# One-hot columns of an edge sort: their index row read from SBUF, half of the value columns made on ScalarE

## The chip, the cores and the metric

The kernel runs on one core of a Trainium2 chip. A core has TensorE (PE, matmuls; "PEld" is its weight load), VectorE (DVE), ScalarE (ACT), GpSimd (POOL) and SyncE (SP, which only issues DMAs here). The engines run their own instruction streams in order and meet at semaphores. SBUF is the on-chip memory, PSUM the eight banks that PE writes. The metric is the time of one execution in microseconds.

## The reference, cut to what matters

3125 nodes with 256 features and 50000 edges. A layer norm, then a graph step and a linear-attention mix that are added, then a mixture of 16 experts:

```
xn  = layernorm(x)
x   = x + gnn(xn, (src, dst)) + mix(xn)
x   = x + ffn(layernorm(x))

gnn:  msgs = mlp(xn[col]);  agg = segment_sum(msgs, row, num_segments=3125);  return mlp(xn + agg)
      (row = src, col = dst)
mix:  q, k, v = split(xn @ Wqkv.T + b);  kn, qn = normalised k, q per head
      kv_mod = einsum('bhni,bhnj,bhne->bhije', kn, kn, v1 / N)      # all pairs of k features
      kv     = einsum('bhnd,bhne->bhde', kn, v1 / N)
      y      = 0.5 * (qn, qn, kv_mod) + scale^2 * (qn, kv) + scale^4 * sum(v1 / N);  y / y[..., 0]
```

The segment sum asks for the edges in order of their source node. The kernel sorts them itself, and the change lies in that sort.

## The kernel before

The nodes lie as 125 partitions x 25 tiles. The kernel runs these stages:

1. **Front pass** (to 184 us): per tile a transpose, the first MLP on PE and ACT, and q, k, v. Meanwhile DVE encodes the edges. For each edge it works out a bucket (the tile of its source), a slot in the sorted order, and two numbers whose product carries both ends of the edge in its exponent, sign and mantissa: `pow_loc` (a power of two from the source's place in its tile) and `val_dst` (from the destination, `encode`, L1056 to L1067).
2. **The sort's columns and the k loop** (184 to 520 us), the stage of this change. The sorted list is a 128 x 416 matrix in bank 4, built as a sum of 400 outer products. Column n of the edges (125 edges, one for each partition) gives two one-hots: `hot_q`, 416 wide, bf16, which has `pow_loc` where an index row equals `slot_q`; and `hot_d`, 128 wide, f16, which has `val_dst` where an index row equals `slot_r`. PE multiplies them, `hot_d` as the weights (L1665). DVE makes both in `columns` (L1130 to L1137). The index row is `iota_q`, an f16 tile in SBUF, of which DVE puts a copy into bank 7 (L1110); both one-hots read the copy, `iota_ps` (L448). Eight pairs of buffers are used in turn, so DVE may be eight columns ahead of PE (`col_mm`).
   The columns of batches 0 and 1 (16 each) come first; DVE's norm step (L1143 to L1146), on which POOL's first k features wait, stands between the two halves of batch 1. Then 25 tiles of the k loop: POOL forms normalised k (`kd`, L668, L669), adds a bias to x (L671), sums v (L677), and makes eight products of all pairs of k features, one for each head, 125 x 512 (`pairs`, L682). ACT copies rows (`k_rows`, L849, L854). DVE makes the 16 columns of batch t + 2 and, among them, three operations for the squares of k (L1158 reads one SBUF tensor, L1161 and L1167 read two). PE multiplies the rows (L1676), eight columns, the products of four heads (L1683), eight more columns, four more heads, and the squares (L1688). POOL may overwrite `pairs` of a half only when PE has used it (`head_mm`), so PE's columns stand ahead of POOL's next products. The order on each engine is written out by hand; `sum_tiles` runs tile 0, a loop of two tiles a turn, and the last ones. The last two tiles have no columns.
3. DVE decodes the sorted list (L1189 to L1197); POOL gathers messages by indirect DMA, PE sums them by source while it and ACT work on q (to about 1170 us).
4. The second MLP, routing, the experts and the output.

`at(i, tiles)` tells whether tile i is one of those named. `step` issues an instruction and waits for it; `chain.add` issues it and counts it. `wait_ge(sem, n)` stops an engine until the count is reached.

Of the kernel before, what the change touches and what calls it, by code (L numbers as in the profile page):

```python
# [5 lines left out]
F32 = mybir.dt.float32  # L6
F16 = mybir.dt.float16
# [9 lines left out]
P, T = 125, 25  # L17
# [67 lines left out]
class Semaphores:  # L85


    def __init__(self, sem):
# [43 lines left out]
        self.col_hot_ok = sem("col_hot_ok")  # L132
        self.col_mm = sem("col_mm")
# [89 lines left out]
def program(nc, x, src, dst, gnn_w1, gnn_b1, gnn_w2, gnn_b2, Wqkv, bqkv, Wproj, bproj, temperature,  # L223
            gate_w, gate_b, ffn_w1, ffn_b1, ffn_w2, ffn_b2, gamma, beta, out):
    ctx = ExitStack()
    with ctx:
# [145 lines left out]
        col_hot = [(b.take([NQ], BF16, parts=P), b.take([128], F16, parts=P)) for _ in range(8)]  # L372
        slot_bits, slot_low, slot_exp, slot_odd, slot_high = [big[:, sorting + NQ * k:sorting + NQ * (k + 1)].bitcast(I32)
# [73 lines left out]

        iota_ps = bank[7][:, 0:NQ // 2].bitcast(F16)  # L448
# [311 lines left out]
        def _(act):  # L760
# [83 lines left out]

            def k_rows(t, turn):
# [5 lines left out]
                if not at(t, (0, 1)):  # L851
# [4 lines left out]
                               ACT.Copy).then_inc(s.v_row_ok, 1)  # L856

            sum_tiles(act, k_rows)
# [156 lines left out]
        def _(dve):  # L1015
            chain = Chain(dve, s.dve_chain)
            def step(ins):
                chain.add(ins)
                chain.wait()
# [36 lines left out]
            def encode():  # L1056
# [6 lines left out]
                step(dve.tensor_scalar(even, rest, 1024.0, None, ALU.is_ge))  # L1063
                step(dve.scalar_tensor_tensor(frac, even, -1024.0, rest, ALU.mult, ALU.add))
                chain.add(dve.scalar_tensor_tensor(rest, even, 1.0, high, ALU.add, ALU.mult))
                step(dve.tensor_scalar(frac, frac, 1.0 / 1024.0, 1.0, ALU.mult, ALU.add))
                step(dve.tensor_tensor(val_dst, frac, rest, ALU.mult))  # L1067
# [42 lines left out]
            chain.add(dve.tensor_copy(bank[7][:, 0:NQ // 2], iota_q.bitcast(F32)))  # L1110
# [17 lines left out]
            step(dve.scalar_tensor_tensor(slot_r, slot_q, -float(SLOT), pos, ALU.mult, ALU.add))  # L1128

            def columns(i, which):  # L1130
                for c in which:
# [4 lines left out]
                    dve.tensor_scalar(hot_q, iota_ps[0:P, :], col(slot_q), col(pow_loc), ALU.is_equal, ALU.mult)  # L1136
                    dve.tensor_scalar(hot_d, iota_ps[0:P, 0:128], col(slot_r), col(val_dst), ALU.is_equal, ALU.mult).then_inc(s.col_hot_ok, 1)  # L1137
# [45 lines left out]
            step(dve.tensor_copy(ends, bank[5][0:NB, 0:1]))  # L1183
            dve.tensor_scalar(past_end, iota_q[0:NB, :], ends, None, ALU.is_ge).then_inc(s.sort_rows_ok, 1)
            dve.wait_ge(s.sort_mm, 3)
            dve.tensor_scalar(edge_bucket, bank[5][0:1, 0:NQ], float(NB - 1), None, ALU.min)
# [398 lines left out]
        def _(pe):  # L1585
# [66 lines left out]
            for g in range(2, T // G):  # L1652
                front(g)
            pe.wait_ge(s.m_evac, T)
            pe.wait_ge(s.qkv_evac, T)
            pe.wait_ge(s.sort_rows_ok, 2)
            mm(bank[5][0:NB, 0:1], tri_in, n_col, start=True, stop=True).then_inc(s.sort_mm, 1)
# [361 lines left out]
```

## Time and profile before

| | |
|---|---|
| Runs | 1667.97 us median of 3 (1665.27 to 1673.26) |
| Profiled execution | 1667.97 us, span 1666.3 us |
| Granted clock of PE, mean | 0.833 |
| PE busy | 1172.9 us, 70% |
| DVE busy | 988.4 us, 59% |
| POOL busy | 1031.6 us, 62% |
| ACT busy | 390.9 us, 23% |

The span runs from the first instruction to the last. The busy shares are means over stages with different limits. Line numbers are those of the kernel before.

### The profile page before, as it was taken

The page shows a single profiled execution, that of the slowest core. Times are in us where ns is not written, and L with a number is a line of the kernel's source. Part 1 is how long each engine was busy: PE and PEld are TensorE (multiplying, and loading weights), DVE is VectorE, ACT ScalarE, POOL GpSimd, SP SyncE. Part 2 cuts the span into 40 slices and gives each one's busy share as a digit, 9 for nine tenths or more (in the row PEclk, how much of TensorE's full clock was granted, in tenths as well). Part 3 has the DMA queues.
Part 4 walks back from the last instruction along what each step waited for, and adds up shares of the span by engine and source line. Part 5 has one row for each costly group of instructions (what it writes and reads, how often), then busy time and mean ns, then how long its engine had stood idle before and what let it go on. Part 6 is the DMA issues. An engine that isn't in the chain of part 4 may idle for free.

```text
span 1666.3 us, 25740 instructions
## 1 busy us (share of the span) xinstructions
PE 1172.9 (70%) x6968; PEld 769.2 (46%) x6969; DVE 988.4 (59%) x2315; ACT 390.9 (23%) x1035; POOL 1031.6 (62%) x1165
## 2 busy tenths in 40 slices
PE   3889777788785467666666666756789279999910
PEld 2656423232232234433344333433478269999900
DVE  5994599999995354444545444444535733333356
ACT  1556300000000122221222222222234013333312
POOL 3697689989998666556656656555500237765525
PEclk9989787777876778787788877888799589999965
DMA  5001000000002444344444434445546132222283
GB/s 143 29 28 35 27 1 0 0 0 0 0 1 67 121 125 125 113 123 115 121 123 116 125 113 144 142 119 144 110 147 221 41 104 70 70 72 70 67 210 107
DMA packets 57119, 145.11 MB, mean 87 GB/s; under 512 B 11117, under 2 KB 24909, under 8 KB 56944
## 3 DMA queue, kind: packets, MB, share of 16 engines
q0 software_dynamic: 33488, 101.80, 21.2%
q1 hardware_dynamic: 23584, 42.74, 8.7%
q8 instruction: 23, 0.38, 0.1%
q14 instruction: 24, 0.20, 0.0%
HBM read 124.91 MB, written 19.59 MB: 87 GB/s over the span
## 4 chain that ended last, share of the span: by engine, by line
PE 44%; DVE 22%; another core or an unknown queue 10%; issue 10%; DVEq 4%; POOL 3%; DMA 3%; ACT 2%; SPq 1%; POOLq 0%; ACTq 0%
PE bank L1719 8%; PE bank L1965 7%; PE bank L1976 7%; DVE node_buf L1219 4%; DVE big L1136 3%; DVE big L1137 3%; PE bank L1665 2%; PE bank L1683 2%; PE bank L1780 2%; DVE big L1273 2%; POOL big L622 2%; PE bank L1760 2%; PE bank L1624 2%; PE bank L1879 2%
## 5 line engine op out<-in xcount | busy, mean ns | idle before, releaser
L705 POOL DMA_INDIRECT big<-msg_rows,big x416 | 405.0, 974 | 268.4 <-issue 88.7
L1219 DVE TENSOR_TENSOR node_buf<-node_buf,bank 125x256 f32 x416 | 174.0, 418 | 364.5 <-PE bank L1719 168.3
L682 POOL TENSOR_TENSOR big<-big 125x512 f32<-125x512 f32 x200 | 233.9, 1201 | 29.1 <-PE bank L1683 29.1
L1719 PE MATMUL bank<-big 128*128 128x256 bf16 x1248 | 199.8, 302 | 36.3 <-DVE node_buf L1219 21.5
L1136 DVE TENSOR_SCALAR big<-bank,big 125x416 bf16<-125x416 f16 x400 | 191.5, 479 | 41.3 <-PE bank L1665 41.3
L1665 PE MATMUL bank<-big 125*128 125x416 bf16 x400 | 129.3, 383 | 71.4 <-DVE big L1137 66.0
L1719 PEld LDWEIGHTS bank<-big 128*128 128x128 bf16 x1248 | 122.5, 107 | 105.5 <-issue 43.6
L898 ACT ACTIVATE big<-bank 128x500 f32<-128x500 f32 (+1 forms) x208 | 108.0, 571 | 193.6 <-remote 149.4
L1760 PE MATMUL bank<-big 128*128 128x250 f32 (+1 forms) x52 | 27.8, 633 | 147.7 <-DVE big L1273 137.9
L1137 DVE TENSOR_SCALAR big<-bank,big 125x128 f16<-125x128 f16 x400 | 131.4, 328 | 0.0
L992 ACT ACTIVATE mid<-bank,const 128x128 f32<-128x128 f32 x256 | 73.2, 368 | 207.3 <-PE bank L1965 194.2
L1976 PE MATMUL bank<-big,mid 128*128 x512 | 121.1, 380 | 0.0
L1665 PEld LDWEIGHTS bank<-big 125*128 125x128 f16 x400 | 40.6, 102 | 174.0 <-DVE big L1137 158.9
L745 POOL DMA_INDIRECT moe_rows<-mid,const x64 | 71.5, 1117 | 76.8 <-DVE mid L1516 73.2
L1976 PEld LDWEIGHTS bank<-big,mid 128*128 128x128 f32 x512 | 92.3, 190 | 10.2 <-issue 0.3
L1780 PE MATMUL bank<-big 128*32 128x250 f32 (+1 forms) x832 | 86.6, 442 | 6.0 <-issue 5.3
L1760 PEld LDWEIGHTS bank<-big 128*128 128x128 f32 x52 | 11.8, 283 | 158.0 <-DVE big L1273 147.4
L1772 PE MATMUL bank<-big,const 96*128 96x250 bf16 (+1 forms) x416 | 68.4, 292 | 20.2 <-ACT big L898 17.5
L1516 DVE TENSOR_TENSOR mid<-bank,node_buf 128x256 f32<-128x256 f32 x64 | 27.2, 425 | 90.8 <-PE bank L1976 74.3
L736 POOL DMA_INDIRECT mid<-xn_rows,const x64 | 63.5, 993 | 27.7 <-issue 12.2
L849 ACT ACTIVATE big<-big 125x256 f32<-125x256 f32 x25 | 10.6, 423 | 297.8 <-POOL big L669 297.8
L1624 PE MATMUL bank<-mid,big 128*125 128x384 f32 x200 | 76.9, 508 | 0.0
(294 smaller groups left out, 2200.9 us busy)
## 6 DMA issues: line engine op xcount, KB each, us to landing
big<-L_ffn_w SPq DMA_DIRECT2D x32, 512.0 KB
big<-msg_rows,big POOLq DMA_INDIRECT x416
big<-moe_rows SPq DMA_DIRECT2D x10, 560.0 KB
msg_rows<-big SPq DMA_DIRECT2D x25, 187.5 KB
xn_rows<-mid POOLq DMA_DIRECT2D x5, 625.0 KB, 5.9
x_buf<-x SPq DMA_DIRECT2D x5, 560.0 KB
big<-xn_rows SPq DMA_DIRECT2D x5, 560.0 KB
out<-big SPq DMA_DIRECT2D x5, 560.0 KB
```

Of the source, the lines that this page charges most:

```text
L682: pool.tensor_tensor(pairs[:, h, :].rearrange("p (d i) -> p d i", i=DH), k[:, h, 0:DH].unsqueeze(1).broadcast_to([P, 16, DH]), windows(k[: ...
L705: pool.indirect_dma_start(msgs[k], None, msg_rows, bass.IndirectOffsetOnAxis(idx_ring[:, half, k:k + 1], 0)).then_inc(msgs_in[k], 16)
L898: act.activation(q_pairs[:, c % 2, 2 * b:2 * b + 2, 0:P * tiles], bview(2 + b, 2, P * tiles), ACT.Square).then_inc(s.q_pairs_ok, 1)
L1136: dve.tensor_scalar(hot_q, iota_ps[0:P, :], col(slot_q), col(pow_loc), ALU.is_equal, ALU.mult)
L1137: dve.tensor_scalar(hot_d, iota_ps[0:P, 0:128], col(slot_r), col(val_dst), ALU.is_equal, ALU.mult).then_inc(s.col_hot_ok, 1)
L1219: dve.tensor_tensor(rows, rows, agg_ps[2 * half + j][0:P, :], ALU.add).then_inc(s.agg_add, 1)
L1624: mm(bank[5 + half][0:P, 0:384], xnT[:, j, k, :], wqkvT[:, k, 384 * half:384 * half + 384], start=k == 0, stop=False)
L1665: mm(bank[4][:, 0:NQ], hot_d, hot_q, skip_group_check=True, **group).then_inc(s.col_mm, 1)
L1719: last = mm(agg_ps[k % 4], hot_src[:, turn, k, :], msgs[slot][:, D * i:D * i + D], start=i == 0, stop=i == 2, skip_group_check=True)
L1780: last = mm(bank[g][32 * h:32 * h + 32, 0:P * tiles], kv[:, g, c, 32 * h:32 * h + 32], q_pairs[:, c % 2, h, 0:P * tiles], start=False, sto ...
L1965: last = mm(bview(2 + j % 2, 4, 128)[:, f, :], w1_turn[j % 2][:, FF * k + 128 * f:FF * k + 128 * f + 128], tokT[:, j % 2, k, :], start=k = ...
L1976: last = mm(bank[6 + j % 2][:, 0:D], hidT[:, j % 2, c, :], w[:, D * c:D * c + D], start=c == 0, stop=c == 3)
```

## The change

Four things change together.

- **Where the index row is read.** `iota_ps`, the copy in bank 7, is gone. Both one-hots on DVE read SBUF: `iota_q` and `iota_r`, both f16.
- **Who makes `hot_d`.** DVE makes it for even columns. For odd columns ACT makes it in two operations: the square of (index - slot_r) into a buffer `col_gap` of two, then relu(-val_dst x square + val_dst), which is val_dst where the square is 0 and 0 elsewhere, as the square is at least 1 there and val_dst is positive. For that the destination's sign moves from `val_dst` to `pow_loc` in `encode`, and two negated tensors are added, over the storage of src and dst. PE waits for ACT's count before odd columns. ACT's columns of batches 0 and 1 stand ahead of its first `k_rows`; those of batch t + 2 stand behind `k_rows(t)`.
- **Order on DVE.** `hot_d` is now made before `hot_q`.
- **Bank 7 in place of bank 5** for the two small matmuls that give the bucket of each group of slots; the first stands earlier on PE, ahead of two waits.

```diff
@@ program
+        col_gap = [b.take([128], F16, parts=P) for _ in range(2)]
+        neg_slot_r = src_i.bitcast(F32)
+        neg_val = dst_i.bitcast(F32)
...
-        iota_ps = bank[7][:, 0:NQ // 2].bitcast(F16)
@@ scalar
+            def columns(i, which):
+
+                def value(c):
+                    act.wait_ge(s.col_gap_ok, i * 8 + c // 2 + 1)
+                    act.activation(col_hot[c % 8][1], col_gap[c // 2 % 2], ACT.Relu, scale=neg_val[:, bass.ds(i * 16 + c, 1)],
+                                   bias=val_dst[:, bass.ds(i * 16 + c, 1)]).then_inc(s.col_val_ok, 1)
+
+                for c in which:
+                    if c >= 8 or not at(i, (0,)):
+                        act.wait_ge(s.col_mm, i * 16 + c - 7)
+                    if c >= 4 or not at(i, (0,)):
+                        act.wait_ge(s.col_val_ok, i * 8 + c // 2 - 1)
+                    act.activation(col_gap[c // 2 % 2], iota_r[0:P, :], ACT.Square,
+                                   bias=neg_slot_r[:, bass.ds(i * 16 + c, 1)]).then_inc(s.col_gap_ok, 1)
+                    if c > which[0]:
+                        value(c - 2)
+                value(which[-1])
+
             def k_rows(t, turn):
...
+                if not at(t, (T - 2, T - 1)):
+                    columns(t + 2, range(1, 16, 2))
+
+            act.wait_ge(s.sort_key_ok, 1)
+            columns(0, range(1, 16, 2))
+            columns(1, range(1, 16, 2))
             sum_tiles(act, k_rows)
@@ vector, encode
                 step(dve.tensor_scalar(even, rest, 1024.0, None, ALU.is_ge))
+                chain.add(dve.tensor_tensor(pow_loc, pow_loc, high, ALU.mult))
                 step(dve.scalar_tensor_tensor(frac, even, -1024.0, rest, ALU.mult, ALU.add))
-                chain.add(dve.scalar_tensor_tensor(rest, even, 1.0, high, ALU.add, ALU.mult))
                 step(dve.tensor_scalar(frac, frac, 1.0 / 1024.0, 1.0, ALU.mult, ALU.add))
-                step(dve.tensor_tensor(val_dst, frac, rest, ALU.mult))
+                step(dve.scalar_tensor_tensor(val_dst, even, 1.0, frac, ALU.add, ALU.mult))
+                step(dve.tensor_scalar(neg_val, val_dst, -1.0, None, ALU.mult))
@@ vector
-            chain.add(dve.tensor_copy(bank[7][:, 0:NQ // 2], iota_q.bitcast(F32)))
...
+            dve.tensor_scalar(neg_slot_r, slot_r, -1.0, None, ALU.mult).then_inc(s.sort_key_ok, 1)
...
                     if c >= 8 or not at(i, (0,)):
                         dve.wait_ge(s.col_mm, i * 16 + c - 7)
-                    dve.tensor_scalar(hot_q, iota_ps[0:P, :], col(slot_q), col(pow_loc), ALU.is_equal, ALU.mult)
-                    dve.tensor_scalar(hot_d, iota_ps[0:P, 0:128], col(slot_r), col(val_dst), ALU.is_equal, ALU.mult).then_inc(s.col_hot_ok, 1)
+                    if c % 2 == 0:
+                        dve.tensor_scalar(hot_d, iota_r[0:P, :], col(slot_r), col(val_dst), ALU.is_equal, ALU.mult)
+                    dve.tensor_scalar(hot_q, iota_q[0:P, :], col(slot_q), col(pow_loc), ALU.is_equal,
+                                      ALU.mult).then_inc(s.col_hot_ok, 1)
...
-            step(dve.tensor_copy(ends, bank[5][0:NB, 0:1]))
+            step(dve.tensor_copy(ends, bank[7][0:NB, 0:1]))
+            dve.wait_ge(s.col_gap_ok, EC // 2)
@@ tensor
+            pe.wait_ge(s.sort_rows_ok, 2)
+            pe.wait_ge(s.col_hot_ok, 1)
+            mm(bank[7][0:NB, 0:1], tri_in, n_col, start=True, stop=True).then_inc(s.sort_mm, 1)
             pe.wait_ge(s.m_evac, T)
             pe.wait_ge(s.qkv_evac, T)
-            pe.wait_ge(s.sort_rows_ok, 2)
-            mm(bank[5][0:NB, 0:1], tri_in, n_col, start=True, stop=True).then_inc(s.sort_mm, 1)
...
                     pe.wait_ge(s.col_hot_ok, i * 16 + c + 1)
+                    if c % 2:
+                        pe.wait_ge(s.col_val_ok, i * 8 + c // 2 + 1)
```

DVE in tile 0 of the k loop, before, from its reduction on (`bank` is the copy of the index row, `big` the one-hots and the k tiles):

```order
L1158 TENSOR_REDUCE big<-big 125x8
L1136 TENSOR_SCALAR big<-bank,big 125x416
L1137 TENSOR_SCALAR big<-bank,big 125x128
L1136 TENSOR_SCALAR big<-bank,big 125x416
L1137 TENSOR_SCALAR big<-bank,big 125x128
L1161 SCALAR_TENSOR_TENSOR big<-big 125x256
L1136 TENSOR_SCALAR big<-bank,big 125x416
L1137 TENSOR_SCALAR big<-bank,big 125x128
L1136 TENSOR_SCALAR big<-bank,big 125x416
L1137 TENSOR_SCALAR big<-bank,big 125x128
L1167 TENSOR_TENSOR big<-big 125x256
```

The same place with the change (`const` holds `iota_q` and `iota_r`; L1188, L1191 and L1197 are what L1158, L1161 and L1167 were):

```order
L1188 TENSOR_REDUCE big<-big 125x8
L1165 TENSOR_SCALAR big<-const,big 125x128
L1166 TENSOR_SCALAR big<-const,big 125x416 x2
L1191 SCALAR_TENSOR_TENSOR big<-big 125x256
L1165 TENSOR_SCALAR big<-const,big 125x128
L1166 TENSOR_SCALAR big<-const,big 125x416 x2
L1197 TENSOR_TENSOR big<-big 125x256
L1165 TENSOR_SCALAR big<-const,big 125x128
L1166 TENSOR_SCALAR big<-const,big 125x416 x2
```

Of each two columns DVE now makes three one-hots in place of four, all from `const`, and they stand around the same three operations for the squares.

ACT between the norm's roots and its first copies of k rows, before:

```order
L839 ACTIVATE big<-big 125x25x8
L840 ACTIVATE big<-big 125x25x8
L849 ACTIVATE big<-big 125x2x128
L854 ACTIVATE big<-big 125x2x128
L468 UNCONDITIONAL_BRANCH
```

And with the change (L861 is the square, L853 the relu, L843 and L844 the norm's roots):

```order
L843 ACTIVATE big<-big 125x25x8
L844 ACTIVATE big<-big 125x25x8
L861 ACTIVATE big<-const,big 125x128 x2
L853 ACTIVATE big<-big 125x128
L861 ACTIVATE big<-const,big 125x128
L853 ACTIVATE big<-big 125x128
L861 ACTIVATE big<-const,big 125x128
L853 ACTIVATE big<-big 125x128
```

Thirty-two such operations, for batches 0 and 1, now stand between the roots and the first `k_rows`; sixteen more stand behind the `k_rows` of each tile that has columns.

## Rows read from the trace of the kernel before

**Rows 1.** Windows, 251 to 491 us: busy us of each engine (instructions), clock, DMA share, GB/s.

```profile
251.00:491.00 240.00, 191.64 (x754) 72.61 (x747) 240.00 (x662) 13.87 (x38) 218.67 (x228) 0.79 0.00 0
```

**Rows 2.** Waits, 230 to 480 us: total us, times, longest.

```profile
PEld bank L1665 <- DVE big L1137: 114.8, 186, 1.3
...
POOL big L682 <- PE bank L1683: 22.5, 20, 1.8
```

**Rows 3.** Line L1167, 225 to 492 us: ns min/median/max, first and last start.

```profile
L1167 DVE TENSOR_TENSOR big<-big x22: 643/1198/1214, 225.6 to 492.0; 125x256 f32<-125x256 f32 x22
```

**Rows 4.** Timeline of DVE in the k stage: start us, us, engine, line, tiles.

```profile
302.21 0.48 DVE L1136 TENSOR_SCALAR big<-bank,big 125x416 bf16<-125x416 f16 x1
302.62 0.33 DVE L1137 TENSOR_SCALAR big<-bank,big 125x128 f16<-125x128 f16 x1
302.87 0.48 DVE L1136 TENSOR_SCALAR big<-bank,big 125x416 bf16<-125x416 f16 x1
...
311.70 0.95 DVE L1161 SCALAR_TENSOR_TENSOR big<-big 125x256 f32<-125x256 f32 x1
...
313.89 1.19 DVE L1167 TENSOR_TENSOR big<-big 125x256 f32<-125x256 f32 x1
```

**Rows 5.** Timeline of POOL: an undisturbed tile, then 314.76 in the loop.

```profile
200.78 8.99 POOL L682 TENSOR_TENSOR big<-big 125x512 f32<-125x512 f32 x8
...
209.72 0.62 POOL L668 TENSOR_TENSOR big<-big 125x256 f32 x1
...
211.34 0.64 POOL L677 TENSOR_TENSOR big<-big 125x256 f32<-125x256 f32 x1
...
314.76 0.80 POOL L668 TENSOR_TENSOR big<-big 125x256 f32 x1
```

**Rows 6.** Lines L1136 and L1137, whole span (columns as rows 3).

```profile
L1136 DVE TENSOR_SCALAR big<-bank,big x400: 473/478/494, 138.0 to 497.7; 125x416 bf16<-125x416 f16 x134
...
L1137 DVE TENSOR_SCALAR big<-bank,big x400: 323/328/336, 138.4 to 498.1; 125x128 f16<-125x128 f16 x134
```

**Rows 7.** Line L1116 (as rows 3), and its second five on DVE's timeline.

```profile
L1116 DVE TENSOR_SCALAR big<-big x25: 249/266/803, 66.1 to 122.9; 125x400 f16<-125x400 f16 x25
...
78.56 2.47 DVE L1116 TENSOR_SCALAR big<-big 125x400 f16<-125x400 f16 x5
```

**Rows 8.** Timelines of DVE, then of POOL, 504 to 513 us.

```profile
504.64 1.09 DVE L1190 TENSOR_SCALAR big<-big 128x416 int32<-128x416 int32 x1
505.65 0.79 DVE L1191 TENSOR_SCALAR big<-big 128x416 int32<-128x416 int32 x1
506.36 0.57 DVE L1192 TENSOR_SCALAR big<-big 128x416 int32<-128x416 int32 x1
...
505.45 0.75 POOL L668 TENSOR_TENSOR big<-big 125x256 f32<-125x256 f32 x1
506.16 0.54 POOL L669 TENSOR_TENSOR big<-big 125x128 f32<-125x128 f32 x1
```

**Rows 9.** Timeline of DVE, the one reader of iota_q in SBUF.

```profile
498.51 1.50 DVE L1184 TENSOR_SCALAR big<-const,big 25x416 f32<-25x416 f16 x1
```

**Rows 10.** Line L1041 (as rows 3).

```profile
L1041 DVE TENSOR_SCALAR node_buf<-x_buf,const x10: 399/740/933, 10.4 to 57.4; 125x256 f32<-125x256 f32 x10
```

**Rows 11.** Timeline of PE, the first tile's products.

```profile
214.09 1.94 PE L1683 MATMUL bank<-big 125*32 125x512 f32 x8
```

**Rows 12.** Timeline around the first columns: DVE, POOL, DVE.

```profile
184.56 0.49 DVE L1136 TENSOR_SCALAR big<-bank,big 125x416 bf16<-125x416 f16 x1 [41.25 <-PE bank L1665]
...
191.98 0.10 POOL L657 MEMSET const<- 128x1 f32 x1
...
195.04 0.36 DVE L1143 TENSOR_SCALAR big<-big 125x400 f32<-125x400 f32 x1
```

**Rows 13.** Groups by line and form: ACT's copy of 256 elements.

```profile
L849 ACT ACTIVATE big<-big 125x256 f32<-125x256 f32 x25 | 10.6, 423 | 297.8 <-POOL big L669 297.8
```

**Rows 14.** Timeline of PE, its wait for rows of group 1.

```profile
56.21 0.43 PE L1599 MATMUL bank<-const,node_buf 125*128 125x125 f32 x2 [1.79 <-DVE node_buf L1041]
```

**Rows 15.** Timeline of DVE, tile 0.

```profile
208.06 4.20 DVE L1161 SCALAR_TENSOR_TENSOR big<-big 125x256 f32<-125x256 f32 x1
```

More of the change, by code:

```diff
@@ L132, in __init__ @@
         self.col_hot_ok = sem("col_hot_ok")
+        self.col_gap_ok = sem("col_gap_ok")
+        self.col_val_ok = sem("col_val_ok")
+        self.sort_key_ok = sem("sort_key_ok")
         self.col_mm = sem("col_mm")
@@ L1182, in _ @@
             dve.wait_ge(s.sort_mm, 2)
-            step(dve.tensor_copy(ends, bank[5][0:NB, 0:1]))
+            step(dve.tensor_copy(ends, bank[7][0:NB, 0:1]))
+            dve.wait_ge(s.col_gap_ok, EC // 2)
             dve.tensor_scalar(past_end, iota_q[0:NB, :], ends, None, ALU.is_ge).then_inc(s.sort_rows_ok, 1)
             dve.wait_ge(s.sort_mm, 3)
-            dve.tensor_scalar(edge_bucket, bank[5][0:1, 0:NQ], float(NB - 1), None, ALU.min)
+            dve.tensor_scalar(edge_bucket, bank[7][0:1, 0:NQ], float(NB - 1), None, ALU.min)
             dve.wait_ge(s.col_mm, EC)
@@ L1694, in _ @@
             pe.wait_ge(s.sort_rows_ok, 3)
-            mm(bank[5][0:1, 0:NQ], ones[0:NB, 0:1], past_end, start=True, stop=True).then_inc(s.sort_mm, 1)
+            mm(bank[7][0:1, 0:NQ], ones[0:NB, 0:1], past_end, start=True, stop=True).then_inc(s.sort_mm, 1)
             k_tile(T - 2, 1)
```

## The prediction, made before the changed kernel was run

> **What bounds the kernel now.** I read the windows first. From 251 to 491 us, the middle of the k stage, VectorE (DVE) is busy 240.00 of 240.00 us, GpSimd (POOL) 218.67, TensorE (PE) 191.64, ScalarE (ACT) 13.87 [rows 1]. The waits of that stage say the same: PE's weight loads waited 186 times for DVE's L1137, POOL 20 times for PE's L1683, and DVE waits for nobody [rows 2]. A tile is one turn of the k loop, and L1167 runs once in each: its first start is at 225.6 and its last of 22 at 492.0, so a tile takes 266.4 / 21 = 12.68 us [rows 3]. In it DVE makes 16 columns at a pitch of 0.41 us for the 416-wide one-hot (302.21 to 302.62) and 0.25 for the 128-wide (302.62 to 302.87), 10.5 us, and the rest are L1158, L1161 and L1167 [rows 4]. POOL's twelve operations of a tile take 8.99 us for the eight products and 2.26 for the other four (209.72 to 211.98) where DVE leaves it alone, 11.25 us [rows 5]. So DVE is the bound and POOL stands 1.4 us behind it.
>
> **What the columns would cost if nothing else ran.** The two one-hots read PSUM now: 478 ns for 416 elements and 328 for 128 [rows 6], a slope of 150 / 288 = 0.52 ns an element. From SBUF, L1116 writes 400 elements of f16 from f16 in 249 ns at its shortest [rows 7]; the change gives the one-hots just such operands (f16 in SBUF, 16 bits out). I take half the slope, 0.26: the pitches become 0.41 - 0.11 = 0.30 and 0.25 - 0.03 = 0.22. The 128-wide one is dropped for odd columns. A tile's columns then cost 16 x 0.30 + 8 x 0.22 = 6.6 us in place of 10.5. By that alone DVE would cease to be the bound.
>
> **What SBUF costs beside POOL.** L1136 and L1137 keep their length whatever POOL does, 473 to 494 ns and 323 to 336 over 400 of each [rows 6]. Operations that L1116 stands for do: 249 ns at the shortest, 803 at the longest, and five of them took 2.47 us at 78.56 with POOL at work [rows 7]. The clearest place is 504 to 508 us: L1190 to L1193 read and write SBUF with one tensor input while POOL works without a pause. Each ends 0.23 us after a POOL operation ends (L1191 at 506.44, L668 at 506.20; L1192 at 506.93, L669 at 506.70), and between two ends of POOL exactly one DVE operation gets through, 0.57 to 1.09 us long, where half the slope of rows 6 gives about 0.3 [rows 8]. L1184 reads the very tile iota_q with a scalar for each partition, as the new columns do: 1.50 us for 416 elements [rows 9]. L1041, with two such scalars, has 399 ns at the shortest and 740 as median [rows 10]. In the k stage L1161 and L1167 already take 0.95 and 1.19 us, each to the end of a POOL operation, and POOL's next one grows from 0.62 to 0.80 [rows 4, 5]. So I count **one DVE operation of this kind for each POOL operation**, and freely only where POOL idles.
>
> Sum for a tile. DVE has 24 one-hots and L1161 and L1167, 26 operations of that kind; POOL has 12. POOL's 12 take 11.25 us, plus 2 x 0.19 for the two that DVE holds up today [rows 5], plus about 0.03 for each of the ten others: their holder streams 0.11 us or less, less than the 0.22 us that cost L668 0.13 (0.75 against 0.62) [rows 8, 5]; 11.9 us. In that time 12 of the 26 get through. The other 14 need an idle POOL, at a mean of 6.6 / 24 = 0.27 us: 3.8 us. The tile takes 11.9 + 3.8 = **15.7 us**. POOL does idle: it waits for PE's products L1683, which wait for the columns, and L1683 of four heads alone runs 1.94 us [rows 11] before POOL may go on. PE's own 191.64 / 240 x 12.68 = 10.1 us fits into 15.7, at a granted clock of 0.79 as before or somewhat lower. Bounds for the unknown, how often DVE gets in: two operations for each of POOL's would give some 12.5 to 13.5 us a tile; none at all 11.25 + 26 x 0.27 = 18.3. I take one, the figure of rows 8.
>
> The Trainium skill bears on this (SBUF — State Buffer, section Who interferes with whom): a DVE instruction in a two-port mode and a GpSimd instruction lock each other out for a whole instruction, and so does one with two SBUF inputs against a GpSimd read. The trace agrees in kind [rows 8]. Taken strictly, with nothing of either hidden, it gives the 18.3 us bound.
>
> **The sum over the kernel.**
> - k loop: 22 tiles x (15.7 - 12.68) = +66 us. The tile before them has 8 more columns to make; DVE gets its 12 operations for POOL's 12, and the rest and PE's 1.94 us come after: +2 us.
> - Its start. Today DVE has waited 41.25 us for PE's first column and runs through to L1143 at 195.04 [rows 12]. Odd columns now need two ACT operations each, and ACT comes to them only after POOL's L657 at 191.98. DVE may not pass column 23 until column 15 is multiplied, which is ACT's eighth value. An ACT operation on 256 elements is 0.42 us [rows 13]; for 128 elements, each square waiting for the relu issued right before it, I take a pitch of 0.35 (bounds 0.2 and 0.5): 192.1 + 16 x 0.35 = 197.7, and the last of DVE's columns behind it, so L1143 at about 198.5: **+3.5** (bounds +1 and +6).
> - ACT in the loop: 16 x 0.35 + 0.7 = 6.3 us a tile, at 0.5 still 8.7, on an engine that is busy 0.7 now (13.87 / 240 x 12.68) [rows 1]. Nothing, while the tile is longer than that. Its values come two columns behind its squares, inside the ring of eight. Its k_rows stand behind the columns now, and its wait there is for column 7 of the batch, multiplied before PE needs those rows.
> - Encoding: one 400-wide operation more on DVE ahead of the group-1 rows that PE already waited 1.79 us for [rows 14]: **+0.6** (0.4 to 0.9). The copy of iota_q to PSUM goes and the negated slot comes, both inside the 41.25 us.
> - Moving the 25x1 matmul forward and to bank 7: nothing. It waits for a DVE count that is finished over 40 us earlier. After the last column everything is as before.
>
> Total 66 + 2 + 3.5 + 0.6 = +72. The profiled execution took 1667.97 us with a span of 1666.3, and it is the median of the runs too: **1740 us**.
>
> **Rivals.**
> - *The new one-hots don't contend with POOL* (the compiler or the two scalars keep them in a slower, harmless form). For: L1136 is harmless and 2 elements a cycle may do without POOL's port. Against: rows 9 and 10. DVE needs at most 6.6 + 2.5 = 9.1 us, POOL becomes the bound at 218.67 / 240 x 12.68 = 11.6 to 12.0: 22 x -0.9 + 4 = -16, **1652 us**. This is the side on which it gets faster, and it decides from the point where fewer than about 12 operations a tile contend. Chance 0.13.
> - *Two get in for each POOL operation*, because the new ones stream only 0.11 us. For: of five L1116 in 2.47 us one slipped between [rows 7], but there POOL waits between its operations. 13 us a tile: 22 x 0.3 + 6 = +13, **1681 us**. Chance 0.07.
> - *POOL holds on*: L1161 at 208.06 took 4.20 us [rows 15], until POOL's L677 had ended at 211.98 [rows 5] and not only to the next end, in the only tile where POOL's products carry no waits. If the new ones meet that too, 18.3 us a tile: 22 x 5.6 + 6 = +129, **1797 us**. Chance 0.08. The skill's rule above would be this case.
> - The forecast: 0.72.
>
> **How the numbers follow.** A tile between 14.0 and 17.5 us gives 1668 + 22 x 1.3 + 6 = 1703 to 1668 + 22 x 4.8 + 6 = 1780. That is the likeliest case's own range. The whole range, 1690 to 1785, leaves out the faster rival and most of the two at the ends. Half a per cent (8 us) is what can be told from no change here. Faster 0.13; same 0.05 (part of the second rival); slower 0.82.
>
> **What would show it.** Right: DVE's 416-wide one-hot at some 0.35 us where POOL idles and 0.6 to 1.2 beside it, its mean above the 478 ns of today; POOL idle before its products 3 us or more a tile, released by PE's head products; 15 to 16.5 us between two starts of the k_diag product on DVE; ACT busy 5 to 7 us a tile and waited for by few; DVE's norm step (L1143 of before) starting at about 198.5 us. Wrong: one-hots of one length whatever POOL does, or two of them inside one POOL operation, or PE waiting for ACT's values in the loop.

## The result, and the profile after

The changed kernel takes 1748.45 us (median of 4 runs, 1746.91 to 1751.52) against 1667.62 us before: a ratio of 1.0482, 95% interval 1.0452 to 1.0512. The forecast was 1740 us. The profiled execution took 1741.06 us, 5.85 below the next of the five, with a span of 1739.3 us. The readings below are of it, so they account for the 73.1 us between the two profiled executions and not for the 80.8 between the medians.

The windows of the k stage (busy us of PE, PEld, DVE, ACT, POOL with their instructions, granted clock, DMA share, GB/s), to be held against [rows 1]:

```profile
251.00:491.00 240.00, 152.56 (x610) 54.07 (x606) 240.00 (x411) 105.81 (x277) 182.10 (x186) 0.73 0.00 0
```

DVE is still busy 240.00 of 240.00 us, but with 411 instructions in place of 662. POOL has fallen from 218.67 to 182.10 us, PE from 191.64 to 152.56, at a clock of 0.73 in place of 0.79. ACT has gone from 13.87 to 105.81. DVE does less and is busy all the same.

The waits of the stage, 230 to 540 us (total us, times, longest), against [rows 2]:

```profile
ACT big L861 <- PE bank L1699: 158.7, 77, 4.2
...
PE bank L1699 <- DVE big L1166: 108.8, 118, 1.8
POOL big L686 <- PE bank L1717: 76.9, 20, 3.9
...
PEld bank L1699 <- ACT big L853: 29.2, 34, 1.1
```

POOL waits 76.9 us in 20 turns for PE's head products, 3.8 us a tile, where it waited 22.5 in 20 turns before; PE waits for DVE's one-hots. ACT waits for PE far more than PE for ACT.

The period of a tile and the two one-hots (ns min/median/max, first and last start in us), against [rows 3, 6]:

```profile
L1197 DVE TENSOR_TENSOR big<-big x22: 1383/1388/1397, 234.6 to 565.9; 125x256 f32<-125x256 f32 x22
...
L1166 DVE TENSOR_SCALAR big<-const,big x400: 371/381/1345, 139.9 to 574.8; 125x416 bf16<-125x416 f16 x134
...
L1165 DVE TENSOR_SCALAR big<-const,big x200: 294/312/1162, 139.7 to 574.3; 125x128 f16<-125x128 f16 x100
```

From 234.6 to 565.9 are 21 tiles, so a tile takes 15.78 us in place of 12.68. The 416-wide one-hot takes 371 ns where it is left alone, less than the 478 of before, and up to 1345. In the k stage its mean is 687 ns (groups of 251 to 491 us: count, busy us, mean ns):

```profile
L1166 DVE TENSOR_SCALAR big<-const,big 125x416 bf16<-125x416 f16 x243 | 157.4, 687 | 0.0
```

One tile on DVE's timeline, then on POOL's (start us, us, engine, line, tiles, count; in brackets the idle time before and what ended it), against [rows 4, 5]:

```profile
332.22 0.63 DVE L1165 TENSOR_SCALAR big<-const,big 125x128 f16<-125x128 f16 x1
332.77 2.42 DVE L1166 TENSOR_SCALAR big<-const,big 125x416 bf16<-125x416 f16 x2
335.11 1.14 DVE L1165 TENSOR_SCALAR big<-const,big 125x128 f16<-125x128 f16 x1
336.17 1.57 DVE L1166 TENSOR_SCALAR big<-const,big 125x416 bf16<-125x416 f16 x2
337.67 0.30 DVE L1165 TENSOR_SCALAR big<-const,big 125x128 f16<-125x128 f16 x1
337.89 0.67 DVE L1166 TENSOR_SCALAR big<-const,big 125x416 bf16<-125x416 f16 x2
338.49 0.30 DVE L1165 TENSOR_SCALAR big<-const,big 125x128 f16<-125x128 f16 x1
...
341.60 1.15 DVE L1165 TENSOR_SCALAR big<-const,big 125x128 f16<-125x128 f16 x1
...
331.43 0.74 POOL L675 TENSOR_TENSOR x_buf<-x_buf,mid 125x256 f32 x1
332.14 0.66 POOL L681 TENSOR_TENSOR big<-big 125x256 f32<-125x256 f32 x1
332.76 4.56 POOL L686 TENSOR_TENSOR big<-big 125x512 f32<-125x512 f32 x4
341.20 4.93 POOL L686 TENSOR_TENSOR big<-big 125x512 f32<-125x512 f32 x4 [3.88 <-PE bank L1717]
```

Between 331 and 337.3 us POOL runs without a pause, and each of DVE's one-hots takes as long as a POOL operation: two in 2.42 us, one in 1.14. From 337.3 to 341.2 POOL is idle, and the same one-hots start 0.22 and 0.30 us apart (337.67, 337.89, 338.49). When POOL starts its products again at 341.20, the one at 341.60 takes 1.15 us. POOL's twelve take 11.9 us (4.93 + 2.4 + 4.56; the records overlap a little, so the four small ones count from start to start), as forecast; its idle time is 3.88.

### The profile page after: what moved, and what is told of

It is laid out like the page before. It is cut to its first block, busy times and chain, and to the rows that moved or that the text cites. A ratio compares the mean times of both kernels' runs of the same rounds, so it can differ in the third digit from the quotient of the medians.

```text
span 1739.3 us, 26789 instructions
## 1 busy us (share of the span) xinstructions
PE 1166.9 (67%) x6968; PEld 761.4 (44%) x6969; DVE 1056.0 (61%) x2116; ACT 544.3 (31%) x1435; POOL 1039.9 (60%) x1165
## 4 chain that ended last, share of the span: by engine, by line
PE 41%; DVE 25%; another core or an unknown queue 11%; issue 10%; POOL 4%; DMA 3%; DVEq 3%; ACT 2%; SPq 1%; POOLq 0%; ACTq 0%
DVE big L1166 7%; PE bank L1753 7%; PE bank L1999 7%; PE bank L2010 6%; DVE node_buf L1250 4%; PE bank L1699 3%; DVE big L1165 2%; DVE big L1304 2%; PE bank L1814 2%; PE bank L1717 2%; POOL big L626 2%; PE bank L1794 2%; PE bank L1655 1%; PE bank L1913 1%
## 5 line engine op out<-in xcount | busy, mean ns | idle before, releaser
L686 POOL TENSOR_TENSOR big<-big 125x512 f32<-125x512 f32 x200 | 240.1, 1230 | 92.5 <-PE bank L1717 92.5
L1166 DVE TENSOR_SCALAR big<-const,big 125x416 bf16<-125x416 f16 x400 | 253.8, 674 | 8.0 <-PE bank L1699 8.0
L1699 PE MATMUL bank<-big 125*128 125x416 bf16 x400 | 134.1, 415 | 150.2 <-DVE big L1166 135.4
L861 ACT ACTIVATE big<-const,big 125x128 f16<-125x128 f16 x200 | 80.0, 401 | 204.1 <-PE bank L1699 188.0
L1165 DVE TENSOR_SCALAR big<-const,big 125x128 f16<-125x128 f16 x200 | 116.4, 582 | 40.7 <-PE bank L1699 40.7
L853 ACT ACTIVATE big<-big 125x128 f16<-125x128 f16 x200 | 93.2, 478 | 0.0
```

Of the source, the lines that this page charges most:

```text
L686: pool.tensor_tensor(pairs[:, h, :].rearrange("p (d i) -> p d i", i=DH), k[:, h, 0:DH].unsqueeze(1).broadcast_to([P, 16, DH]), windows(k[: ...
L853: act.activation(col_hot[c % 8][1], col_gap[c // 2 % 2], ACT.Relu, scale=neg_val[:, bass.ds(i * 16 + c, 1)], bias=val_dst[:, bass.ds(i * 1 ...
L1165: dve.tensor_scalar(hot_d, iota_r[0:P, :], col(slot_r), col(val_dst), ALU.is_equal, ALU.mult)
L1166: dve.tensor_scalar(hot_q, iota_q[0:P, :], col(slot_q), col(pow_loc), ALU.is_equal, ALU.mult).then_inc(s.col_hot_ok, 1)
L1699: mm(bank[4][:, 0:NQ], hot_d, hot_q, skip_group_check=True, **group).then_inc(s.col_mm, 1)
```

## The experiments

Each run was timed beside the kernel before on its own chip; the medians of before lie between 1658.5 and 1669.65 us there, so runs are compared by their ratio. The theory throughout: of DVE's operations of the kind of the new one-hots, or with two SBUF inputs, one gets in for each POOL operation while POOL works, and they run freely only while POOL idles. N is the number of such operations in a tile, M that of POOL's. The tile of a run is the mean of 20, from the start of the k product in tile 2 to that in tile 22 of its trace. Most runs differ from the changed kernel; e2 and e7 differ from the kernel before.

**e1: the index row from PSUM again, ACT's half kept.** (N = 2.)

```diff
+        iota_ps = bank[7][:, 0:NQ // 2].bitcast(F16)
...
-                        dve.tensor_scalar(hot_d, iota_r[0:P, :], col(slot_r), col(val_dst), ALU.is_equal, ALU.mult)
-                    dve.tensor_scalar(hot_q, iota_q[0:P, :], col(slot_q), col(pow_loc), ALU.is_equal,
+                        dve.tensor_scalar(hot_d, iota_ps[0:P, 0:128], col(slot_r), col(val_dst), ALU.is_equal, ALU.mult)
+                    dve.tensor_scalar(hot_q, iota_ps[0:P, :], col(slot_q), col(pow_loc), ALU.is_equal,
```

As the copy takes bank 7 again, the two small matmuls go back to bank 5 and to their old place here, and so in e6, e8, e10, e11 and e12.

> The changed kernel with the index row read from PSUM again (and the small matmuls in bank 5 again); ACT's half of the value columns stays. Theory (each SBUF one-hot on DVE waits for one POOL operation): the contention goes, DVE needs 16 x 0.41 + 8 x 0.25 + 2.4 = 11 us a tile and POOL becomes the bound at 11.7 to 12.4 us a tile; the late start of about 6 us stays; about 1658 us (1650 to 1668). Rival (ACT's two operations and PE's wait for them are what costs): tiles stay at 15.8 us, 1748 us.

Ratio 0.9943 (0.9919 to 0.9967), 1662.01 us. The source of the index row (with the small matmuls' place) takes the change from 4.8% slower to 0.6% faster, with ACT's half kept: ACT's half isn't what costs the 4.8%. But a tile took 12.67 us on the mean, more than the 11.7 to 12.4 expected, and unevenly: most took 9.4 to 11.7 us, and those with a hold in them 17.2 to 21.7. (This execution, at 1669.91 us, was the second slowest of ten between 1652.14 and 1670.1; how many holds the others had was not seen.) Line L1194, the k temporary, which reads two SBUF tensors, and the timelines of one such place:

```profile
L1194 DVE SCALAR_TENSOR_TENSOR big<-big x25: 402/610/11294, 214.4 to 513.1; 125x256 f32<-125x256 f32 x25
...
244.08 11.28 DVE L1194 SCALAR_TENSOR_TENSOR big<-big 125x256 f32<-125x256 f32 x1
...
243.87 8.99 POOL L688 TENSOR_TENSOR big<-big 125x512 f32<-125x512 f32 x8
252.81 0.63 POOL L674 TENSOR_TENSOR big<-big 125x256 f32 x1
...
254.43 0.65 POOL L683 TENSOR_TENSOR big<-big 125x256 f32<-125x256 f32 x1
```

DVE stood for 11.28 us at one operation of 0.42 while twelve POOL operations went by, one behind the other; it got in when POOL stopped at 255.08. Four of the 25 in that execution were held so, 11.28 to 11.29 us each, and a fifth 8.19 us. The case of [rows 15] looks like the same thing: it lasted over six POOL operations.

**e2: the index row from SBUF, all on DVE.** (N = 34, M = 12.) The kernel before with the two sources changed and the copy to PSUM left out.

> The kernel before with nothing changed but the source of the index row: both one-hots read iota_q and iota_r in SBUF, all on DVE. Theory (one DVE operation with SBUF sources through for each POOL operation): 34 of the kind in a tile, 12 get through beside POOL's 11.9 us, 22 need an idle POOL at 0.26 us each, 5.7 us; 17.6 us a tile, +4.9 x 22 and some 3 for the first tile, about 1779 us (1765 to 1795), slower than the changed kernel. Rival (ACT is what costs): no slower than before, 1668 us or less, as DVE's one-hots alone are shorter. Rival (two get through for each): 24 beside POOL, 10 x 0.26 = 2.6, 14.5 us a tile, 1711 us.

Ratio 1.0689 (1.0658 to 1.0721), 1782.97 us; a tile took 17.56 us where 17.6 was expected. This shows the cause most directly: nothing but the source of the index row differs from the kernel before; the order of the one-hots and the place of the small matmuls are the old ones. Without ACT's help the change costs more, as ACT's half takes 8 operations a tile from DVE.

**e3: POOL's products in halves.** (N = 26, M = 20.) The changed kernel, same elements.

```diff
-                    pool.tensor_tensor(pairs[:, h, :].rearrange("p (d i) -> p d i", i=DH),
-                                       k[:, h, 0:DH].unsqueeze(1).broadcast_to([P, 16, DH]),
-                                       windows(k[:, h, 1:DH + 1], 16, 1), ALU.mult).then_inc(s.pairs_ok, 1)
+                    for half in range(2):
+                        last = pool.tensor_tensor(pairs[:, h, 256 * half:256 * half + 256].rearrange("p (d i) -> p d i", i=DH),
+                                                  k[:, h, 0:DH].unsqueeze(1).broadcast_to([P, 8, DH]),
+                                                  windows(k[:, h, 1 + 8 * half:DH + 1 + 8 * half], 8, 1), ALU.mult)
+                    last.then_inc(s.pairs_ok, 1)
```

> The changed kernel with each of POOL's eight products in two operations of half the size: the same elements, 20 POOL operations a tile in place of 12. Theory (one for each POOL operation): POOL's time grows by some 8 x 0.05 to 12.3 us, 20 of DVE's 26 get through beside it, 6 need 1.6 us; 13.9 us a tile in place of 15.8, about 1707 us (1695 to 1722). Rival (the two engines share the port by time, so that the sum of their work sets the tile): POOL's work is a little more, no gain, 1748 to 1765 us.

Ratio 1.0325 (1.0299 to 1.0351), 1724.5 us; a tile took 14.75 us on the mean, 13.0 and 16.5 in turn. The direction is that of the theory and against the sharing by time: cutting POOL's work into more pieces made the kernel faster. The size was off by 0.9 us a tile, and the rows say where:

```profile
344.73 5.42 POOL L687 TENSOR_TENSOR big<-big 125x256 f32<-125x256 f32 x8 [0.16 <-PE bank L1719]
...
352.56 5.22 POOL L687 TENSOR_TENSOR big<-big 125x256 f32<-125x256 f32 x8
360.85 5.76 POOL L687 TENSOR_TENSOR big<-big 125x256 f32<-125x256 f32 x8 [3.06 <-PE bank L1719]
```

Eight halves take 5.22 and 5.42 us, where four wholes took 4.56 and 4.93: with the other four, 2.4, and over all 20 tiles POOL needs 13.1 us, not 12.3. Its idle time, 0.16 in one tile and 3.06 in the next, comes to the 6 x 0.27 = 1.6 a tile of the count. The count was right, the price of a cut was not.

**e4: ACT only from batch 2 on.**

```diff
-            columns(0, range(1, 16, 2))
-            columns(1, range(1, 16, 2))
             sum_tiles(act, k_rows)
...
-                    if c % 2 == 0:
+                    if c % 2 == 0 or at(i, (0, 1)):
                         dve.tensor_scalar(hot_d, iota_r[0:P, :], ...
```

The counts that ACT, DVE and PE wait for follow suit.

> The changed kernel with DVE making all value columns of batches 0 and 1, ACT only from batch 2 on. Theory: DVE's norm step starts at about 195.5 to 196.5 us in place of 200.9, everything after it moves with it, about 5 us less than the changed kernel: 1743 us. Rival: the k loop is bound by DVE anyway and the late start is made up in the loop: no difference from the changed kernel.

Ratio 1.0434 (1.0406 to 1.0463) against 1.0482: 0.5% less, though the two intervals overlap a little. In the trace DVE's norm step starts at 193.55 us in place of 200.89, 7.3 us earlier (it is earlier than the 195.04 of before too), and the tiles stay at 15.78 us. The late start is seen in the trace; the intervals don't tell what it is worth in the whole time.

**e5: POOL's products two by two.** (N = 26, M = 8.)

```diff
-                for h in range(H):
+                for h in range(0, H, 2):
...
-                    pool.tensor_tensor(pairs[:, h, :].rearrange("p (d i) -> p d i", i=DH),
-                                       k[:, h, 0:DH].unsqueeze(1).broadcast_to([P, 16, DH]),
-                                       windows(k[:, h, 1:DH + 1], 16, 1), ALU.mult).then_inc(s.pairs_ok, 1)
+                    pool.tensor_tensor(pairs[:, h:h + 2, :].rearrange("p h (d i) -> p h d i", i=DH),
+                                       k[:, h:h + 2, 0:DH].unsqueeze(2).broadcast_to([P, 2, 16, DH]),
+                                       head_windows(k[:, h:h + 2, 1:DH + 1], 16, 1), ALU.mult).then_inc(s.pairs_ok, 2)
```

> The changed kernel with POOL's eight products in four operations of two heads each: the same elements, 8 POOL operations a tile in place of 12. Theory (one DVE operation for each POOL operation): POOL needs 11.7 us, 8 of DVE's 26 get through beside it, 18 need an idle POOL at 0.27 us, 4.9 us; 16.6 us a tile in place of 15.8, so +0.8 x 22 = +18 on the changed kernel's 1748: about 1766 us (1757 to 1780). Rival (POOL's busy time alone sets what DVE loses): no change or a little less, 1740 to 1750 us.

Ratio 1.0508 (1.0467 to 1.0548), which is not apart from the changed kernel's 1.0482; by the time alone this is inconclusive, and the 1766 us expected (1.059) was too high. The trace has the tile at 16.22 us in place of 15.77:

```profile
333.25 4.28 POOL L692 TENSOR_TENSOR big<-big 125x1024 f32<-125x1024 f32 x2
342.51 4.51 POOL L692 TENSOR_TENSOR big<-big 125x1024 f32<-125x1024 f32 x2 [4.99 <-PE bank L1723]
...
335.47 2.12 DVE L1171 TENSOR_SCALAR big<-const,big 125x128 f16<-125x128 f16 x1
```

POOL's work shrank to 11.2 us (4.28 + 4.51 + 2.4), its idle time grew from 3.88 to 4.99, where the count gives 18 x 0.27 = 4.9, and a 128-wide one-hot lasted 2.12 us beside one double product. The count holds again; I had given too little for the merging.

**e6: only the 416-wide one-hot from SBUF.** (N = 18, M = 12.)

> The changed kernel with the 128-wide one-hot reading PSUM again and only the 416-wide one reading SBUF. Theory: 16 + 2 operations of the kind in a tile, 12 get through beside POOL's 11.9 us, 6 need an idle POOL at 0.30 us, 1.8 us; 13.7 us a tile (the PSUM one-hots may cost a slot here and there, so up to 14.5), 2.1 x 22 = 46 below the changed kernel: about 1702 us (1695 to 1722). Rival (a threshold, where any stream of SBUF one-hots holds DVE to one for each POOL operation with nothing in between): the 8 others take slots too, 15.8 us a tile, 1748 us.

Ratio 1.0321 (1.0292 to 1.0349), 1710.15 us; a tile took 14.51 us, at the upper end of what was expected. Six free ones at 0.30 give 13.7, and POOL's idle time was 2.76 us a tile in place of 1.8. Its timelines say why (DVE, then POOL; L1169 is the 416-wide one-hot, L1168 the 128-wide):

```profile
333.00 1.51 DVE L1169 TENSOR_SCALAR big<-const,big 125x416 bf16<-125x416 f16 x2
334.43 0.41 DVE L1200 TENSOR_TENSOR big<-big 125x256 f32<-125x256 f32 x1
334.76 0.33 DVE L1168 TENSOR_SCALAR big<-bank,big 125x128 f16<-125x128 f16 x1
335.02 0.67 DVE L1169 TENSOR_SCALAR big<-const,big 125x416 bf16<-125x416 f16 x2
...
332.50 0.58 POOL L675 TENSOR_TENSOR big<-big 125x128 f32 x1
...
337.14 9.30 POOL L688 TENSOR_TENSOR big<-big 125x512 f32<-125x512 f32 x8 [2.76 <-PE bank L1719]
```

Once a tile a one-hot (here at 333.00) starts 0.08 us before the end of a POOL operation and gets in only at the next, so 11 get in and 7 are left: L1200 and six one-hots. And DVE works in order: three 128-wide PSUM one-hots stand among those seven and take 0.25 us each of the time in which POOL idles. 6 x 0.30 + 0.33 + 3 x 0.25 = 2.9. The count N alone leaves out what stands between the operations that wait.

**e7: the kernel before, k squares' temporaries in PSUM.** (N = 0.) Nothing of the change is in it.

```diff
-        k_tmp = b.take([H, DH], parts=P)
-        k_sum = b.take([H], parts=P)
+        k_tmp = bank[6][0:P, 256:512].rearrange("p (h d) -> p h d", h=H)
+        k_sum = bank[6][0:P, 248:256]
```

> The kernel before, with the sum and the temporary of DVE's k squares (L1158, L1161) placed in PSUM (bank 6), so that L1161 and L1167 read one SBUF and one PSUM tensor. Theory (two SBUF inputs are what makes these two wait for POOL): both take about 0.42 us in place of 0.95 and 1.19, DVE's tile shrinks by 1.2 us to 11.5, POOL at 11.3 to 11.6 is the bound beside it; 11.6 us a tile, -1.1 x 22 = -24, about 1645 us (1640 to 1655). Rival (any DVE operation on these tiles waits for POOL): no change, 1668 us.

Ratio 0.9846 (0.9821 to 0.9871), 1630.93 us; a tile took 11.44 us in place of 12.7. Two tensors moved, no instruction added or removed. DVE is still full (200.00 of 200 us from 251 to 451) with POOL at 195.66, so DVE remains the bound, just.

**e8: everything out of POOL's way.** e1, with e4's start and e7's temporaries.

> The index row from PSUM, ACT's half of the value columns from batch 2 on, and the k squares' temporaries in PSUM: nothing on DVE in the k loop reads two SBUF tensors or runs in a form that waits for POOL. Theory: no lock-outs as in the first PSUM run (11.28 us held), DVE needs 16 x 0.41 + 8 x 0.25 + 1.1 = 9.7 us a tile, POOL's 11.3 us is the bound with nothing held up; 11.3 to 11.6 us a tile: -1.2 x 22 = -27 and +0.6 for the encoding, about 1642 us (1636 to 1652). Rival (PE's chain through pairs, heads and ACT's values sets a floor above POOL): 12 us a tile or more, 1654 us.

Ratio 0.9776 (0.9757 to 0.9795), 1621.39 us, the fastest of all and faster than the range expected (1636 to 1652 us beside 1668 is 0.981 to 0.990). The mean tile of 11.06 us is below POOL's own 11.25 because DVE starts the loop behind POOL and catches up: its first three tiles took 9.4 us, the fourth 10.2, and all further ones 11.2. The windows, 251 to 451 us, and the k temporary:

```profile
251.00:451.00 200.00, 146.37 (x717) 62.76 (x710) 170.94 (x482) 121.27 (x322) 200.00 (x215) 0.89 0.00 0
...
L1193 DVE SCALAR_TENSOR_TENSOR bank<-big,bank x25: 418/420/456, 207.9 to 482.3; 125x256 f32<-125x256 f32 x25
```

POOL is busy 200.00 of 200.00 us and DVE 170.94: the bound has passed to POOL, and nothing on DVE is held (418 to 456 ns, all 25).

**e9: the changed kernel with e7's temporaries.** (N = 24, M = 12.)

> The changed kernel with only the sum and the temporary of the k squares in PSUM: 24 of DVE's operations wait for POOL in place of 26. Theory (one for each POOL operation, 12 a tile): POOL 11.3 + 0.3 us, 12 of DVE's get through beside it, 12 need an idle POOL at 0.27 us, 3.3 us; 14.9 us a tile in place of 15.8, -0.9 x 22 = -19 on the changed kernel: ratio to before about 1.037 (1729 us where before is 1668). Rival (the two k operations cost nothing in the changed kernel, as DVE waits anyway): no difference, 1.048.

Ratio 1.0367 (1.0324 to 1.0411); a tile took 14.99 us. Two operations fewer of the kind, 0.8 us a tile less. Ratio and tile are as expected (1.037, 14.9), but in part by luck: POOL was busy 11.41 us a tile and not 11.6, and idle 3.58 and not 3.2, probably because the k operations, though they no longer wait for POOL, still take their turn on DVE.

**e10: only the 128-wide one-hot from SBUF, with e7's temporaries.** (N = 8, M = 12.)

> The changed kernel with the 416-wide one-hot reading PSUM, the 128-wide one for even columns reading SBUF, and the k squares' temporaries in PSUM: 8 operations of the kind in a tile, fewer than POOL's 12. Theory: all 8 get through beside POOL, each after a wait to the end of a POOL operation, so two columns cost DVE about 1.13 us in place of 0.82 to 1.06 and a tile 9 to 10 us; POOL's 11.5 us is the bound: 11.3 to 12 us a tile, -1.1 x 22 + 6 for the late start = -18 against before, ratio about 0.989 (0.983 to 0.996). Rival (each such operation costs DVE or POOL in full, whatever their number): 8 x 0.8 us on DVE's 9.7, 16 us a tile, ratio 1.05.

Ratio 0.9903 (0.9874 to 0.9932); a tile took 11.88 us. Eight such operations beside twelve of POOL's cost little: below M there is no cliff. But they aren't free. e12 differs from this run only in the source of these eight: its tile is 11.11 us and its ratio 0.9838, so the eight cost 0.8 us a tile, about 0.1 each, and some 0.6% in all. And the bound is not POOL's time alone, as I expected: from 251 to 451 us DVE is busy 200.00 us, its waits for POOL counted, and POOL 189.93.

**e11: e8 without e7's temporaries.** (N = 2.)

> The first PSUM run with DVE making all value columns of batches 0 and 1, ACT only from batch 2 on; the k squares' temporaries stay in SBUF, so this is the fastest version so far but for that. Theory (what it lacks is that a DVE operation with two SBUF inputs can be held over many POOL operations in a row): its trace shows L1194 (the k temporary) at 8 to 11 us some 3 to 7 times in 25, a tile of 12.0 to 12.7 us on the mean in place of 11.1, ratio to before 0.990 (0.985 to 0.996) against 0.978. Rival (the late start was the whole difference between the first PSUM run, 0.994, and the fastest, 0.978): ratio 0.978 to 0.982 and no operation over 2 us.

Ratio 0.9855 (0.9812 to 0.9899). The ratio is just within what the theory gave, but the trace is not: the k temporary took at most 1.28 us there, none was held for long, as the rival had it, and a tile took 11.60 us. That execution, at 1625.63 us, was the fastest of four that reached 1643.49. Whether the slower ones had holds was not seen.

**e12: e1 with e7's temporaries.** (N = 0.)

> The first PSUM run (ratio 0.994, k temporary held up to 11.3 us six times) with only the k squares' temporaries moved to PSUM. Theory (the holds cost it what it lacks): nothing is held, 11.1 to 11.5 us a tile, ratio 0.983 (0.978 to 0.987), the late start of some 6 us being all that parts it from the fastest version. Rival (the holds are made up for, POOL being the bound either way): ratio 0.991 to 0.997.

(Where the expectation counts six long holds in e1, its trace has five.) Ratio 0.9838 (0.9797 to 0.9879) against e1's 0.9943: with one move of two tensors e1 gains 1.0%, and a tile takes 11.11 us in place of the 12.67 of e1's slow execution. This pair differs in nothing else, and shows what the two SBUF inputs cost there. It can't part the long holds from the ordinary waits of 0.6 to 1.3 us, but the pair e11 and e8 can in part: in e11's trace, with ordinary waits only, the tile is 0.5 us longer than e8's (11.60 against 11.06). If that holds in e1 too, about 1 us of its 1.56 goes with the long holds.

All together. By the theory POOL idles for (N - M) times the pitch of a free operation, 0.26 to 0.30 us, and the tile is POOL's busy time plus that:

| Run | N | M | idle by the count, us | POOL idle, us | POOL busy, us | tile, us | ratio |
|---|---|---|---|---|---|---|---|
| e2 | 34 | 12 | 22 x 0.26 = 5.7 | 5.73 | 11.83 | 17.56 | 1.0689 |
| e5 | 26 | 8 | 18 x 0.27 = 4.9 | 4.96 | 11.26 | 16.22 | 1.0508 |
| changed | 26 | 12 | 14 x 0.27 = 3.8 | 3.86 | 11.91 | 15.77 | 1.0482 |
| e9 | 24 | 12 | 12 x 0.27 = 3.2 | 3.58 | 11.41 | 14.99 | 1.0367 |
| e3 | 26 | 20 | 6 x 0.27 = 1.6 | 1.61 | 13.14 | 14.75 | 1.0325 |
| e6 | 18 | 12 | 6 x 0.30 = 1.8 | 2.76 | 11.75 | 14.51 | 1.0321 |
| e10 | 8 | 12 | none | 0.57 | 11.32 | 11.88 | 0.9903 |
| e1 | 2 | 12 | none | 1.00 | 11.67 | 12.67 | 0.9943 |
| e11 | 2 | 12 | none | 0 | 11.60 | 11.60 | 0.9855 |
| e7 | 0 | 12 | none | 0.23 | 11.21 | 11.44 | 0.9846 |
| e12, e8 | 0 | 12 | none | 0 | 11.11, 11.06 | 11.11, 11.06 | 0.9838, 0.9776 |

All times are means of the 20 tiles. The pitches were set before the runs. The idle time follows the count within 0.1 us in e2, e3, e5 and the changed kernel; e9 and e6 are above it by 0.3 and 1.0, and e1 falls out of it altogether: its two operations with two SBUF inputs, which the count would let through, were held over many of POOL's. POOL is the bound, with no idle time, in e8, e11 and e12.

What the count doesn't tell is what makes an operation one of the kind. Reading a tensor in SBUF is not enough: the reduction, with one SBUF tensor in, keeps its length in the kernel before, where all 25 of it fall into POOL's work:

```profile
L1158 DVE TENSOR_REDUCE big<-big x25: 399/402/408, 206.4 to 519.6; 125x8 f32<-125x256 f32 x25
```

Whether the new one-hots wait because of the shorter form in which DVE runs them, no run tells: none had them read SBUF in the form that costs the time of before.

## Why the prediction came out as it did

- **The tile, 15.7 us forecast, 15.77 measured; its term +66 us, 68 by the measured tile.** Shown step by step: one-hots 0.30 and 0.22 us apart when free, POOL's twelve in 11.9 us, its idle time 3.88 (3.8 forecast), DVE full. e2, e3 and e5 show the count and not only the sum: POOL's idle time follows N and M both ways. PE at a lower clock (0.73) had room, as reckoned.
- **Why not 18.3 us.** The twelve operations that got in beside POOL's made POOL's work 11.91 us in place of 11.25, so they cost 0.7 us together, and not 12 x 0.27 = 3.2 as in the strict bound. What part of one operation runs beside the other was not looked into. The Trainium skill (SBUF — State Buffer, Who interferes with whom) says of a DVE instruction in a two-port mode and a GpSimd instruction that whichever issues first has the shared ports for its whole length, while the other is blocked. The trace agrees in kind (two one-hots in 2.42 us beside POOL's products of 1.2, two in 0.67 when POOL idles); where taken strictly it differs from the measured 15.77 us, the measurement decides.
- **ACT's late start, +3.5 forecast: a miss in size.** With the encoding's +0.6 it made 4.1 us by DVE's norm step; measured 5.85 (195.04 to 200.89):

```profile
192.92 0.69 ACT L861 ACTIVATE big<-const,big 125x128 f16<-125x128 f16 x2 [0.72 <-POOL const L661]
...
195.15 0.48 ACT L853 ACTIVATE big<-big 125x128 f16<-125x128 f16 x1
195.72 0.40 ACT L861 ACTIVATE big<-const,big 125x128 f16<-125x128 f16 x1
196.03 0.48 ACT L853 ACTIVATE big<-big 125x128 f16<-125x128 f16 x1
...
198.67 0.86 ACT L853 ACTIVATE big<-big 125x128 f16<-125x128 f16 x2
...
200.89 0.36 DVE L1173 TENSOR_SCALAR big<-big 125x400 f32<-125x400 f32 x1
```

  The square of 128 elements takes 0.40 us and the relu, with a scale for each partition besides, 0.48, so a pair takes 0.88 us (195.15 to 196.03) and not 0.70. ACT's eighth value ended at 199.53, 6.6 us after its first square and not 5.6: 1.0 of the 1.75 us missed. DVE's norm step came 1.4 us behind it and not 0.8, another 0.6. Front and encoding brought 0.7 us (DVE's first one-hot on PE's release at 185.26 in place of 184.56), 0.6 of which was forecast.
- **The first tile, +2 forecast, 3.2 measured**: from the norm step to the k product of tile 1, 30.55 us before and 33.71 after. From there to POOL's first gather (521.96, now 598.62) the sum is +76.7 us; 3.6 of that came back in later stages, which I did not follow up.
- **ACT in the loop, nothing forecast.** ACT is busy 105.81 / 240 x 15.78 = 7.0 us a tile (6.3 forecast). PE's weight loads did wait for it, 34 times and 29.2 us in all, which the prediction had named as a sign of being wrong: this step missed, and "waited for by few" was too strong. That the waits cost nothing in the tile is argued and not tested: DVE was full for the whole window, and POOL's idle time is what the count gives without them.
- **Moving the 25x1 matmul: nothing.** The trace shows it at 183.96 us, before PE's first column as ever. It was not tried alone.
- **The rivals.** No contention: the result and e2 exclude it. Two for each: it gave 14.5 us a tile for e2, which took 17.56, and 12.5 to 13.5 for the changed kernel, which took 15.77. POOL holds on: it did not happen to the new one-hots, of which the longest of 600 took 1.35 us, but it is real: e1 had it on the operation with two SBUF inputs. I had bound it to the tile whose products carry no waits; e1's do carry them. What decides whether an operation is held or gets in at the next end was not found: L1194 started 0.19 us into a product both where it was held 11.29 us (329.24) and where it took 1.26 (317.59).

The measured time is 8.5 us above the forecast, and the profiled execution 1.1. In the latter, terms that were too small (+1.7 the start, +1.2 the first tile, +2 the tiles) and the 3.6 that came back later nearly cancel, which is luck. The other 7.4 us lie between that execution and the median; which stage they lie in was not seen.

## What to carry to other kernels

Before moving a stream of DVE operations from PSUM to SBUF to make each shorter, count how many of them, per piece of work, must pass POOL's operations. Here those that fit under POOL's own count cost about 0.1 us each, and each one more cost its full pitch, 0.26 to 0.30 us, in which POOL had to idle. A shorter operation gains little while it must wait for POOL. And look at two-input DVE operations beside a busy POOL, to which that count doesn't apply: placing what gives one of the two inputs in PSUM added no instruction here and made the kernel 1.5% faster.

## What the runs showed of the hardware that was not expected

- A DVE operation with two SBUF inputs can be held over ten and more POOL operations in a row: 11.28 us for 0.42 of work (e1). The one-input, 16-bit one-hots were held over two POOL operations in a row in no run; the nearest to it are the 22 of e6 that started 0.08 us before an end and got in at the one after.
- Splitting one 512-element POOL product in two cost (13.14 - 11.91) / 8 = 0.15 us of POOL's time in e3, and merging two into one of 1024 saved (11.91 - 11.26) / 4 = 0.16 us in e5, both beside a busy DVE, with one more or one less of DVE's operations let in for each.
- In e7 the DVE records of the 416-wide one-hot are longer than in e8 while their starts stay as close as ever:

```profile
300.54 0.62 DVE L1138 TENSOR_SCALAR big<-bank,big 125x416 bf16<-125x416 f16 x1
300.94 0.47 DVE L1139 TENSOR_SCALAR big<-bank,big 125x128 f16<-125x128 f16 x1
301.19 0.62 DVE L1138 TENSOR_SCALAR big<-bank,big 125x416 bf16<-125x416 f16 x1
```

  0.62 us long, but 0.40 to the next start. The length of a record there says nothing of the cost; the distance between starts does. Why they differ was not sought.
